# A recommender on one core: a shorter ring of gathered rows, and another order of the last tile's first product

## What was changed

The ring of the last two tiles has 16 columns in place of 32, so it holds four chunks in place of eight; by AREAS, three areas are handed to w1 slabs early (two before) and one late (two before). The sums of tile 4 among the feature additions of tile 3 are spread as 2, 4, 4, 1 in place of 0, 6, 4, 1. In the last tile's first product, chunk 5 is multiplied ahead of the turn of chunk 11 and chunk 6 ahead of chunk 11's product; right ahead of that turn TensorE also does two matmuls of 512 columns into acc[0], whose result nothing reads.

```diff
-REDUCED = {(128, 128): [0, 2, 2, 1], (128, 64): [0, 4, 4, 1], (64, 64): [0, 3, 2, 0], (64, 32): [0, 6, 4, 1],
+REDUCED = {(128, 128): [0, 2, 2, 1], (128, 64): [0, 4, 4, 1], (64, 64): [0, 3, 2, 0], (64, 32): [2, 4, 4, 1],
            (32, 32): [3, 4, 2, 0]}
...
-LAST_BAG_ORDER = [0, 1, 2, 3, 8, 9, 4, 10, 5, 11, 6, 7, 12]
-LAST_TURNS = {4: 3, 5: 4, 12: 5}
+LAST_BAG_ORDER = [0, 1, 2, 3, 8, 9, 4, 10, 5, 6, 11, 7, 12]
+LAST_TURNS = {4: 3, 6: 4, 12: 5}
+
+BUSY = {6: 2}
...
-RING, LAST_RING = 64, 32
+RING, LAST_RING = 64, 16
 AREA = 16
...
                 def arrive(at):
                     k, unit = order[at]
                     if p == 0 and tile.last and k in LAST_TURNS:
+                        for _ in range(BUSY.get(k, 0)):
+                            nc.tensor.matmul(acc[0][:, :], ident, w2[1][:, 0, 0:512], start=True, stop=True)
                         turn_bags(tile, LAST_TURNS[k])
```

## The computation

```python
pooled = emb_table[x].sum(axis=2)            # x: 512 x 26 x 8 indices, rows of 64 floats
feat = pooled.reshape(512, 26 * 64)          # 1664 features
for w1, b1, w2, b2 in three_layers:          # hidden sizes 1024, 1024, 512
    h = relu(feat @ w1 + b1)
    feat = relu(h @ w2 + b2 + feat)
return sigmoid(feat @ lin_w + lin_b)
```

## Where the time went without the edit

| what | value |
|---|---|
| time, median of 3 | 1066.97 us (1065.95 to 1067.85) |
| profiled execution: time, span | 1067.7 us, 1065.9 us |
| GpSimd (POOL) busy | 770.6 us, 72% |
| chain that ended last | POOL 70%, issue 23%, PE 4%, DMA 2% |
| one gather (L522), x808 | 0.945 us busy, one every 1.25 us |
| gather, median from issue to landing | 2.7 us |
| TensorE idle ahead of the turn of chunk 11 of the last tile | 2.63 us, to 1021.76 us |
| granted TensorE clock 1016-1020, 1022-1034, 1036-1060 us | 1.00, 0.50, 1.00 |

### One profiled run, no edit

The page is one execution under the profiler, slowest core; times in us unless marked ns, Lnnn a source line. Parts: engine busy times, 40 slices in busy tenths (PEclk is TensorE's granted clock), DMA queues, the critical chain, the costliest instruction groups (busy, mean ns, idle before and its releaser), DMA issues.

```text
span 1065.9 us, 14467 instructions
## 1 busy us (share of the span) xinstructions
PE 574.0 (54%) x3845; PEld 324.1 (30%) x3845; DVE 128.8 (12%) x157; ACT 137.3 (13%) x420; POOL 770.6 (72%) x819
## 2 busy tenths in 40 slices
PE   0003001200999870302799970300699998998888
PEld 0001000000445530101355640100254654456556
DVE  0101001001020221010020220010101210111101
ACT  0000000000122220000121220000121232232312
POOL 6777777777777777777777777777777777777720
PEclk9999555655999995655899995655799999998979
DMA  9941311311344531311334622311228237959983
GB/s 360 393 124 28 106 29 27 106 29 27 126 140 126 200 107 28 106 28 28 125 99 144 221 77 61 104 30 28 91 80 274 77 116 258 327 189 338 363 308 130
DMA packets 67478, 148.12 MB, mean 139 GB/s; under 512 B 21575, under 2 KB 21718, under 8 KB 67398
## 3 DMA queue, kind: packets, MB, share of 16 engines
q1 hardware_dynamic: 36908, 103.18, 26.7%
q0 software_dynamic: 26080, 26.76, 10.9%
q10 hardware_dynamic: 4410, 17.27, 4.3%
HBM read 147.14 MB, written 0.00 MB: 138 GB/s over the span
## 4 chain that ended last, share of the span: by engine, by line
POOL 70%; issue 23%; PE 4%; DMA 2%; ACT 0%; DVE 0%; POOLq 0%; ACTq 0%
POOL rows L522 70%; PE acc L793 3%; DMA rows<-table,idx_all 2%; POOL slot L522 1%; PE turned L733 0%; DMA idx_all<-idx 0%; DVE bags L547 0%; POOLq L357 0%; PE turned L719 0%; PE acc L752 0%; ACT by_batch L604 0%; PE lin_ps L841 0%; ACT hidden L612 0%; PE turned L741 0%; ACT y L696 0%
## 5 line engine op out<-in xcount | busy, mean ns | idle before, releaser
L522 POOL DMA_INDIRECT rows<-table,idx_all x808 | 763.8, 945 | 248.4 <-issue 244.9
L793 PE MATMUL acc<-slot,feat 128*32 128x128 f32 (+4 forms) x1380 | 249.4, 407 | 53.9 <-ACT feat L596 47.8
L793 PE MATMUL acc<-w_sb,hidden 128*128 128x416 f32 (+3 forms) x1280 | 243.8, 441 | 8.7 <-ACT hidden L617 5.2
L721 PE MATMUL turned<-consts,bags 128*128 128x128 f32 x39 | 10.3, 400 | 408.7 <-DVE bags L547 398.6
L793 PEld LDWEIGHTS acc<-slot,feat 128*32 128x32 f32 (+2 forms) x1380 | 131.9, 156 | 148.6 <-issue 79.2
L793 PEld LDWEIGHTS acc<-w_sb,hidden 128*32 128x32 f32 (+2 forms) x1280 | 120.2, 147 | 104.4 <-issue 80.7
L547 DVE TENSOR_REDUCE bags<-rows 128x128 f32<-128x1024 f32 (+2 forms) x75 | 90.5, 1229 | 500.9 <-DMA rows<-table,idx_all 500.8
L721 PEld LDWEIGHTS turned<-consts,bags 128*128 128x128 f32 x39 | 6.3, 197 | 415.9 <-DVE bags L547 308.9
L555 DVE TENSOR_TENSOR feat<-turned,feat 128x384 f32<-128x384 f32 (+4 forms) x72 | 31.8, 446 | 382.1 <-PE turned L733 348.6
L596 ACT ACTIVATE feat<-turned 128x512 f32<-128x512 f32 (+4 forms) x23 | 9.2, 398 | 486.0 <-PE turned L721 249.3
L604 ACT ACTIVATE by_batch<-acc 128x416 f32<-128x416 f32 (+4 forms) x88 | 39.6, 450 | 189.7 <-PE acc L793 177.9
(11 more groups left out here) (26 smaller groups left out, 80.2 us busy)
## 6 DMA issues: line engine op xcount, KB each, us to landing
slot<-w SPq DMA_DIRECT2D x134, 512.0 KB
slot<-table SPq DMA_DIRECT2D x1280, 0.2 KB
slot<-w SPq DMA_DIRECT2D x63, 256.0 KB, 5.0
slot<-table ACTq DMA_DIRECT2D x896, 0.2 KB
w_sb<-w ACTq DMA_DIRECT2D x2, 6656.0 KB, 38.6
rows<-table,idx_all POOLq DMA_INDIRECT x808, 2.7
rows<-w SPq DMA_DIRECT2D x18, 512.0 KB, 8.0
w_sb<-w ACTq DMA_DIRECT2D x1, 3328.0 KB
```

The lines of the kernel that those rows point to most:

```text
L522: nc.gpsimd.indirect_dma_start(place, None, table_d, bass.IndirectOffsetOnAxis(ap=idx_all[:, chunk.index + g:chunk.index + g + 1], axis=0) ...
L721: last = nc.tensor.transpose(out, bag, ident)
L793: last = nc.tensor.matmul(sum_of(tile, p, s)[j * m:(j + 1) * m, 0:blocks[s].width], source[:, k], weights[:, column:column + blocks[s].width],
```

## Expected

GpSimd's gathers were taken to bound the kernel up to about 1021 us, then TensorE's own work. A 6.3 us stall less 2.3 us of slack gave +4.0 us, or 1071 us; with a possible clock gain, 1070.5 us, range 1063 to 1073.5.

## Measured

Run time stayed within half a per cent, up by 0.47%.

The changed kernel took 1072.94 us (median of 5, 1071.81 to 1073.57) against 1067.75 us for the kernel before on the same chip; the ratio is 1.0047, with a 95% interval of 1.0035 to 1.0058. It is slower by about 5 us. The profiled execution took 1071.81 us, with a span of 1070.0 us, against 1067.7 and 1065.9 us before.

A forecast was written before the change was run, and what follows sets the result against it.

The forecast's parts named there:

- the prediction of a slower kernel: Whole kernel: slower by over 0.2%, chance 0.47; within 0.2% had 0.25, faster by over 0.2% had 0.28.
- The stall: Tile 5's first gather waits for the sum of tile 4's chunk 12; GpSimd stands still about 6.3 us.
- The other case that the prediction gave: Chunk 12 of tile 4 lands in the page's median of 2.7 us, making GpSimd's wait about 2 us.
- I see no other stall: Gathers elsewhere: the sums that the remaining chunks wait for come earlier than their gathers.
- The slack of 2.3 us at the end: Tile 5's last sum ends at 1023.61 us, its turn starts at 1025.90; closing this gives back about 2.3 us.
- The net of +4.0 us: Whole kernel: 6.3 us of GpSimd waiting less 2.3 us given back at the end, or 1071 us.
- the clock, which the prediction gave less than an even chance to hold: TensorE in the last tile's layer 0: idle matmuls may keep full clock, 4 us to gain, chance less than half.
- a long stall with a held clock: Whole kernel: GpSimd waits the full 6.3 us but TensorE keeps full clock, giving about 1067 us.
- the point estimate of 1070.5 us: Whole kernel: predicted time 1070.5 us, with a range of 1063 to 1073.5.
- the price of the clock: Last tile: layer 0 takes 10.4 us mostly at half clock, layer 1 6.4 us at full; 4 us to gain.
- 4 us to win: Last tile's layer 0: gain if TensorE keeps full clock, from 10.4 us against layer 1's 6.4 us.
- The idle matmuls: TensorE near the end: they may keep the clock up, worth 4 us, given less than half.

## Afterwards

### Why the prediction of a slower kernel held, and where its sum was off

The main cause of the loss: tile 5 starts again at ring column 0, and with 16 columns that is where tile 4's last chunk lies, so tile 5's first gather waits for the sum of the chunk gathered just before it. GpSimd stood still for 5.40 us (5.70 us of waiting where 0.30 is usual), and gathering is what sets the pace up to the last sum. The changed kernel took 1072.94 us against 1067.75, a ratio of 1.0047. Two runs show it from both sides. With the restart at column 0 taken out of the changed kernel and all else kept, it ran at 0.9987 of the time of before (0.9976 to 0.9997) instead of 1.0047. With only that wait put into the kernel before, its ring of 32 columns kept, it ran at 1.0031 (1.0015 to 1.0048).

- **The stall** was predicted as 6.3 us, from the end of the awaited sum in the trace of before. The mechanism was right, the size a little high: 5.40 us. The sum of the awaited chunk started 5.95 us after its last gather (958.41 to 964.36 us); before it had been 7.15 us (955.50 to 962.65). The other case that the prediction gave, a landing in 2.7 us, did not come.
- **"I see no other stall"** did not hold in the profile. Tile 4's chunk 10 waited for the sum of chunk 6, which VectorE makes only after tile 3's feature additions; in the trace of before that sum ended about 0.4 us ahead of the gather that would now need it, and in the changed kernel 1.50 us of waiting were added there. It was also there with the restart taken out (1.73 us of waiting), and that kernel was not slower; without the idle matmuls it was gone (0.33 us), and that kernel was as slow. So it does not decide the outcome.
- **The slack of 2.3 us at the end** was right: the turn of the last chunk followed its sum by 2.29 us before and by 0.17 us after.
- **The net of +4.0 us** came out near the measured +0.47% (5 us), but partly by errors that cancel. The last sum came 8.17 us later in the profile, not 6.3: the two stalls are 6.9 us of it, and about 1.4 us is an offset between the two executions. And the clock, which the prediction gave less than an even chance to hold, held: layer 0 of the last tile took 7.17 us in place of 10.39, 3.2 us less. For a long stall with a held clock the prediction's own sum was about 1067 us, and 1072.94 us was measured; that the point estimate of 1070.5 us lay near is in part luck.
- **The step that failed is the price of the clock**, "4 us to win". It took the shorter layer 0 as a shorter kernel. In fact the end hangs on a second chain: the program loads layer 1's w1 slabs, from the fourth on, only when the last gathers have landed. In the changed kernel SyncE issued those ten loads one right behind the other from 1031.34 us on; the last was issued at 1037.65 us and took 11.34 us to land, with the DMA engines full, and TensorE stood 0.73 and 1.31 us waiting for slabs. Of the 3.2 us won in layer 0 that leaves, as an estimate, about 1.2 us. The wait for slabs ended 17.4 us after the end of the last sum in the changed kernel and without the restart (1031.78 to 1049.13, 1023.39 to 1040.78), and 17.0 us after it without the idle matmuls and with the order and the idle matmuls alone (1028.37 to 1045.41, 1024.07 to 1041.06); with the stall alone, where SyncE did wait about 1 us for a slot, it was 19.1 us (1031.32 to 1050.42). A TensorE that is faster ahead of that moment gains only up to it. So the kernel before with the new order and the idle matmuls alone, which had layer 0 down to 7.16 us, was no faster than before by any measurable amount (0.9993, 0.9982 to 1.0005).
- **The idle matmuls** did nothing that could be measured in the changed kernel: without them the clock stayed at 1.00 through the same stretch, and the ratio was 1.0044 (1.0028 to 1.0061). Nor did a short layer 0 need them: with the stall alone put into the kernel before it took 7.24 us.

TensorE's half clock also came back where slabs were awaited: with the order and the idle matmuls alone, the granted clock fell to 0.66 on average over 1040 to 1044 us, around waits of 0.85 and 0.93 us, a mixture of the 1.2 and the 2.4 GHz level. Behind the slab waits it also fell in the other three runs: to 0.76 over 1040 to 1044 us with the restart taken out, to 0.57 over 1046 to 1050 us without the idle matmuls, to 0.71 over 1052 to 1056 us with the stall alone. From the end of the waits to the end of the span these four took 22.0 to 22.7 us, the changed kernel 20.9 us. The Trainium skill, "TensorE: Matmul & The Clock Gate", section "HAM oscillation — how this bites in real kernels", describes a matmul kernel whose DMA waits throw the clock back to half rate again and again; these four runs agree, but in the changed kernel the clock stood at 1.00 from 1044 us until TensorE's work ended, behind waits of 0.73 and 1.31 us.

What stays open: the parts do not quite add up. The stall alone cost 0.31%, and all the rest without it gained 0.13%, which makes +0.18% where +0.47% was measured. Part of it may be that the parts are not independent: put into the kernel before, the stall was partly taken up by TensorE's backlog, which the new order removes, and it came with a layer 0 that was 3.2 us shorter, a gain that the new order and the idle matmuls then cannot bring a second time. The intervals are also wide enough for much of the difference, and no run tells these apart. Nor did a run load layer 1's slabs earlier, so that the second chain is read from traces and not tested by itself.

### What to carry to other kernels

When a ring is made smaller, follow the position at which each new stage starts, not only the number of chunks in flight: a restart at a fixed column can put the first load of a stage right behind the last one of the stage before, and one wait on the longest chain then costs nearly its full landing time (5.40 us here, for a landing of 5.9 us). A gain on one engine near the end is worth only the distance to the next chain; look for what that engine will wait for when it comes earlier, here the weights that may only be loaded when the last gathers are done.

### What the runs showed of the hardware

The landing of a gather went with what else the DMA engines carried. In the changed kernel the chunk that GpSimd waited for, with no gather behind it, landed after 5.9 us (DMA share 0.74 over 958 to 962 us and 0.97 over 962 to 966), while the last chunk of tile 5, also with none behind it, landed in 1031.35 - 1028.86 = 2.5 us at shares of 0.25 and 0.13. With the stall alone put into the kernel before, that last chunk took 1030.90 - 1025.84 = 5.1 us, at a share of 1.03 over 1024 to 1026 us, 0.81 over 1026 to 1028 and 0.08 over 1028 to 1030. The Trainium skill, "DMA: Bandwidth & Descriptors", section "Queues, rings and completion order", says that each DMA engine takes turns packet by packet between the queues that have work for it; a gather beside a stream of slabs would then land later, which agrees with the 5.9 and 2.5 us, though no run here changed the slab stream alone.

The clock did not fall with every wait. In the kernel before it had fallen to 0.50 when TensorE stood idle for 2.63 us ahead of chunk 11's turn; without the idle matmuls in the changed kernel it stood idle for 2.21 us at the same place and stayed at 1.00. What else differed between the two, no run takes apart.
